# Far one-hots in a PSUM bank, and memory sums in strips of 32 output rows

### What does this kernel compute?

```
# layer 2, over 524288 edges: weights per edge, summed at the destination
e     = leaky_relu(a_src[src] + a_dst[dst], 0.2)
alpha = softmax of e over the edges with the same dst
agg   = segment_sum(h[src] * alpha, dst)          # 4 heads x 4 experts, then gates and experts

# layer 8, per token and head: product keys pick 16 of 16384 rows
final_scores, final_indices = _pk(x, Wq_pk, pk_keys)      # 8 heads x 16 rows a token
k = einsum('bnhk,bnhkd->bnhd', kv_scores, keys_table[ind])
v = einsum('bnhk,bnhkd->bnhd', kv_scores, values_table[ind])
out = causal attention of q over k, v, times Wo
```

### What does the change do?

In the edge loop the far one-hots `is_high` move from SBUF to one PSUM bank; the selected destination scores, which had a bank for each batch parity, share one bank. In the memory layer the weights become the stationary operand and the gathered row of 256 values the moving one. Each token's weights stand in 8 columns of a 32-column strip whose other columns are zero; the four tokens of a round write to four strips of 32 PSUM rows, and four rounds accumulate into the same bank. ScalarE then copies the 128 x 256 sums to SBUF, TensorE transposes them in two halves, and ScalarE places them into the key and value tiles. The tiles `work` now lie in `same`, with waits that keep them apart, to make room.

```diff
-                is_high = [sbl(f"is_high{k}", [P, BATCH, FAR]) for k in range(2)]
...
-                look, ad_bank = core.bank[4:6], core.bank[6:8]
+                look, ad_bank = core.bank[4:6], core.bank[6]
+                is_high = [core.bank[7][:, k * BATCH * FAR:(k + 1) * BATCH * FAR].rearrange("p (c h) -> p c h", h=FAR)
+                           for k in range(2)]
...
                             if half == 0:
-                                pe.wait_ge(s_feat, START + m * FEAT + 2)
+                                pe.wait_ge(s_feat, START + m * FEAT + FEAT + 2)
...
-    QUARTERS = 4
+    QUARTERS = 8
...
+    STRIP = 32
+    TURNS = STRIP // H
+    BATCHES = ROUNDS // TURNS
+    KEEP_AT, FLIP_AT = 0, 1
...
-            work = [sb(f"work{p}", [P, NK]) for p in range(2)]
+            work = [same[:, :, :].rearrange("p k c -> p (k c)")[:, p * NK:(p + 1) * NK] for p in range(2)]
...
-            mix = [sb(f"mix{b}", [P, QTOKENS, H]) for b in range(2)]
+            mix = [sb(f"mix{b}", [P, QROUNDS, GROUP, STRIP]) for b in range(2)]
+            summed = sb("summed", [P, KV])
...
+                    shape = [P, QROUNDS // TURNS, GROUP, H]
+                    now = weightT[:, q * QTOKENS:(q + 1) * QTOKENS].rearrange("p (a b j) -> p b a j", b=TURNS, j=GROUP)
+                    for b in range(TURNS):
+                        dve.tensor_tensor(mix[Q % 2][:, b:QROUNDS:TURNS, :, b * H:(b + 1) * H],
+                                          now[:, b, :, :].unsqueeze(3).to_broadcast(shape),
+                                          head_mask[:, :].unsqueeze(1).unsqueeze(1).to_broadcast(shape), ALU.mult
+                                          ).then_inc(s_mix, 1)
...
+                def keep(n):
+
+                    act.wait_ge(s_acc, START + (n + 1) * TURNS + RING)
+                    if n:
+                        act.wait_ge(s_qw, START + q_uses["flip", n - 1] + 1)
+                    act.activation(summed[:, :], kv_bank[:, 0:KV], ACT.Copy).then_inc(s_kept, 1)
+
+                def place_sums(n):
+
+                    T, many = n // BATCHES, TURNS * GROUP
+                    act.wait_ge(s_qw, START + q_uses["flip", n] + 1)
+                    first = n % BATCHES * many
+                    at = k_place(T) * P + first
+                    for to, half, done in ((kT[:, :, at:at + many], 0, s_kc), (vT[:, :, first:first + many], 1, s_vc)):
+                        last = act.activation(to.rearrange("p h (b j) -> p j b h", j=GROUP),
+                                              q_bank[:, half * P:(half + 1) * P].rearrange("p (j b h) -> p j b h", j=GROUP, h=H),
+                                              ACT.Copy).then_inc(done, 1)
...
+                def flip(n):
+
+                    pe.wait_ge(s_kept, START + n + 1)
+                    q_free("flip", n)
+                    for half in range(2):
+                        last = pe.transpose(q_bank[:, half * P:(half + 1) * P], summed[:, half * P:(half + 1) * P],
+                                            core.ident[:, :])
+                    last.then_inc(s_qw, 1)
...
                     if k % QROUNDS == 0:
-                        pe.wait_ge(s_kc, START + Q)
-                        pe.wait_ge(s_vc, START + Q)
-                        pe.wait_ge(s_mix, START + Q + 1)
+                        pe.wait_ge(s_mix, START + 2 + (Q + 1) * TURNS)
+                    if k % TURNS == 0:
+                        pe.wait_ge(s_kept, START + T * BATCHES + k // TURNS)
                     pe.wait_ge(s_land[k % RING], (T0 + T) * (ROUNDS // RING * GROUP * 16) + (k // RING + 1) * (GROUP * 16))
                     for j in range(GROUP):
-                        token = (k * GROUP + j) % QTOKENS
-                        at = token * H
-                        w = mix[Q % 2][:, token, :]
-                        pe.matmul(kv_bank[:, at:at + H], ring[k % RING][:, j, 0:D], w, start=True, stop=True)
-                        at += QTOKENS * H
-                        last = pe.matmul(kv_bank[:, at:at + H], ring[k % RING][:, j, D:KV], w, start=True, stop=True)
+                        last = pe.matmul(kv_bank[j * STRIP:(j + 1) * STRIP, 0:KV], mix[Q % 2][:, k % QROUNDS, j, :],
+                                         ring[k % RING][:, j, :], start=(k % TURNS == 0), stop=(k % TURNS == TURNS - 1))
                     last.then_inc(s_acc, 1)
```

More of the change, by code:

```diff
@@ L1640, in exponents @@
                             base = m * FEAT + 2 * FEAT
-                            ad = ad_bank[k][:, 0:BATCH * HEADS].rearrange("p (c h) -> p c h", h=HEADS)
+                            ad = ad_bank[:, 0:BATCH * HEADS].rearrange("p (c h) -> p c h", h=HEADS)
                             dve.wait_ge(s_gs[k], (m - k) * (BATCH * 8) + BATCH * 16)
@@ L1729, in _ @@
                                 mask(m, m, half)
-                        exponents(0, 0)
+                            if m == 0:
+                                exponents(0, 0)
                         messages(0, 0, True)
@@ L1803, in select @@
                                 at = (half * HALF + c) * HEADS
-                                last = pe.matmul(ad_bank[k][:, at:at + HEADS],
+                                last = pe.matmul(ad_bank[:, at:at + HEADS],
                                                  masked[c * P // GROUP][:, c * P % GROUP:c * P % GROUP + P],
@@ L1957, in memory_and_tropical @@
     CANDS_AT = {6: 0, 19: 1}
+    ranked_at = sorted(RANK_AT)
     FINAL_AT = {7: 0, 10: 1, 13: 2, 16: 3, 20: 4, 21: 5, 23: 6, 24: 7}
+    final_at = sorted(FINAL_AT)
     WEIGH_AT, WEIGHED_AT, TURN_AT, ROWS_AT = 25, 26, 27, 28
@@ L2010, in memory_and_tropical, with batch_of @@
         q_use("norm", 0), q_use("pk", 0, 0), q_use("pk", 0, 1)
+    def batch_of(slot, k, offset):
+        n = slot * BATCHES + k // TURNS - 1
+        return n if k % TURNS == offset and 0 <= n < NT * BATCHES else None
     for slot, k in mem_rounds():
+        if batch_of(slot, k, FLIP_AT) is not None:
+            q_use("flip", batch_of(slot, k, FLIP_AT))
         if k in QUERY_AT and slot >= 1:
@@ L2165, in memory_and_tropical @@
         s_wt, s_wexp, s_rows, s_mix = sem("weigh"), sem("weigh_exp"), sem("rows_ready"), sem("mix_ready")
-        s_acc, s_kc, s_vc = sem("accumulated"), sem("k_copied"), sem("v_copied")
+        s_acc, s_kc, s_vc, s_kept = sem("accumulated"), sem("k_copied"), sem("v_copied"), sem("sums_kept")
         s_land = core.memory_gathered[0:RING]
@@ L2244, in rank @@
                         dve.max_index(place[:, p, h, 0:8], best[:, p, h, 0:8], sims[p]).then_inc(s_rank, 1)
+                    dve.wait_ge(s_final, START + (T * H + sum(at < ranked_at[i] for at in FINAL_AT)) * FINAL)
                     for p in range(2):
-                        dve.match_replace(work[p][:, :], best[:, p, h, 0:8], sims[p], LOWEST).then_inc(s_rank, 1)
+                        dve.match_replace(work[p], best[:, p, h, 0:8], sims[p], LOWEST).then_inc(s_rank, 1)
                     dve.wait_ge(s_rank, START + base + 6)
                     for p in range(2):
-                        dve.max(best[:, p, h, 8:16], work[p][:, :]).then_inc(s_rank, 1)
+                        dve.max(best[:, p, h, 8:16], work[p]).then_inc(s_rank, 1)
                     dve.wait_ge(s_rank, START + base + 8)
                     for p in range(2):
-                        dve.max_index(place[:, p, h, 8:16], best[:, p, h, 8:16], work[p][:, :]).then_inc(s_rank, 1)
+                        dve.max_index(place[:, p, h, 8:16], best[:, p, h, 8:16], work[p]).then_inc(s_rank, 1)
                     dve.wait_ge(s_rank, START + base + 10)
@@ L2298, in finals @@
                     dve.wait_ge(s_final, START + base + 6)
+                    dve.wait_ge(s_rank, START + (T * H + sum(at <= final_at[h] for at in RANK_AT)) * RANK)
                     dve.tensor_tensor(same[:, :, :], places[:, :].unsqueeze(1).to_broadcast([P, K, CAND]),
@@ L2334, in mix_quarter @@
                         dve.wait_ge(s_acc, START + (Q - 1) * QROUNDS + RING)
-                    dve.tensor_tensor(mix[Q % 2][:, :, :],
-                                      weightT[:, q * QTOKENS:(q + 1) * QTOKENS].unsqueeze(2).to_broadcast([P, QTOKENS, H]),
-                                      head_mask[:, :].unsqueeze(1).to_broadcast([P, QTOKENS, H]), ALU.mult).then_inc(s_mix, 1)
+                    shape = [P, QROUNDS // TURNS, GROUP, H]
[5 more added lines that the diff above has]
+                                          ).then_inc(s_mix, 1)
                 def find_top(T, h):
@@ L2472, in _ @@
                 if NT:
+                    for b in range(2):
+                        dve.memset(mix[b][:, :, :, :], 0.0).then_inc(s_mix, 1)
+                    dve.wait_ge(s_mix, START + 2)
                     prepare(0)
@@ L2513, in weigh_exp @@
                     act.activation(weight[:, :, :], weight[:, :, :], ACT.Exp).then_inc(s_wexp, 1)
[L2515 to L2525, removed]
+                def keep(n):
```

(28 more changed lines are left out.)

### What did one profiled run look like?

How to read it: one execution, slowest core, us unless ns; L and a number is a source line. 1 busy time by engine, 2 the same in 40 slices (tenths; PEclk the granted TensorE clock), 3 DMA queues, 4 the chain that set the end, 5 groups by cost and what they waited for, 6 DMA issues and landing times. The chain is left out here.

```text
span 27799.5 us, 373742 instructions
## 1 busy us (share of the span) xinstructions
PE 22252.2 (80%) x110888; PEld 18756.6 (67%) x110888; DVE 18389.6 (66%) x38886; ACT 10973.8 (39%) x18916; POOL 16581.7 (60%) x12518
## 2 busy tenths in 40 slices
PE   8968888888888886444698885888876988957998
PEld 6757777777777774112487773778754887837888
DVE  5546666666666663896777774877756787744443
ACT  2336666666666652354223332233332233330000
POOL 2238888888888861000477770777743777716776
PEclk9979999999999987555555556555555555565555
DMA  0012212222222210000132220222211332303333
GB/s 23 11 33 37 37 37 37 37 37 37 37 37 37 37 27 21 6 1 8 56 90 86 86 84 20 87 87 86 86 54 47 90 88 85 88 22 93 103 103 96
DMA packets 673580, 1509.56 MB, mean 54 GB/s; under 512 B 224402, under 2 KB 301207, under 8 KB 671388
## 3 DMA queue, kind: packets, MB, share of 16 engines
q0 software_dynamic: 524288, 1116.47, 16.6%
q1 hardware_dynamic: 148252, 380.32, 4.1%
HBM read 1482.72 MB, written 6.95 MB: 54 GB/s over the span
## 5 line engine op out<-in xcount | busy, mean ns | idle before, releaser
L2219 POOL DMA_INDIRECT fm_ring<-in_table,fm_rowsT x8192 | 8769.2, 1070 | 3573.4 <-issue 2390.6
L1569 POOL DMA_INDIRECT f_from_src<-source_table,f_src_row x4096 | 7148.7, 1745 | 1331.0 <-issue 1313.0
L1819 PE MATMUL bank<-f_spread,f_is_low 128*128 128x320 f32 x32768 | 5501.8, 331 | 1174.9 <-DVE f_spread L1701 1174.0
L2414 DVE SCALAR_TENSOR_TENSOR fm_acc<-fm_spread,fm_wt,fm_acc 128x1024 f32<-128x1024 f32 x4064 | 5002.6, 1282 | 1881.7 <-ACT fm_spread L2570 1733.6
L1819 PEld LDWEIGHTS bank<-f_spread,f_is_low 128*128 128x128 f32 x32768 | 5316.5, 206 | 1237.8 <-issue 1237.8
L2733 PEld LDWEIGHTS bank<-fm_mix,fm_ring 128*128 128x128 f32 x16384 | 4449.0, 321 | 1064.4 <-DMA fm_ring<-in_table,fm_rowsT 452.7
L2733 PE MATMUL bank<-fm_mix,fm_ring 128*128 128x8 f32 x16384 | 4386.1, 341 | 381.3 <-DMA fm_ring<-in_table,fm_rowsT 337.0
L2735 PE MATMUL bank<-fm_mix,fm_ring 128*128 128x8 f32 x16384 | 4574.0, 353 | 0.0
L2735 PEld LDWEIGHTS bank<-fm_mix,fm_ring 128*128 128x128 f32 x16384 | 4322.2, 322 | 0.0
L1755 ACT ACTIVATE f_is_low<-f_apart,f_one 128x512 fp32r<-128x512 f16 x4096 | 2963.6, 724 | 2222.6 <-PE bank L1819 1782.2
L2570 ACT ACTIVATE fm_spread<-bank 128x512 f32<-128x512 f32 x4096 | 2218.5, 594 | 3092.4 <-PE bank L2779 2222.8
(11 more groups left out here) (388 smaller groups left out, 26190.5 us busy)
## 6 DMA issues: line engine op xcount, KB each, us to landing
f_low_row<-dst_bits SPq DMA_DIRECT2D x256, 512.0 KB
f_high_row<-dst_bits SPq DMA_DIRECT2D x256, 512.0 KB
fm_ring<-in_table,fm_rowsT POOLq DMA_INDIRECT x8192
g_adj<-in_adj SPq DMA_DIRECT2D x64, 1024.0 KB, 5.2
f_from_src<-source_table,f_src_row POOLq DMA_INDIRECT x4096
fm_stacked<-fm_parts SPq DMA_DIRECT2D x96, 64.0 KB, 2.0
f_w<-in_experts_w SPq DMA_DIRECT2D x4, 1152.0 KB
out<-x_resident SPq DMA_DIRECT2D x1, 4096.0 KB, 16.2
```

What stands on the lines that cost most here:

```text
L1569: pool.indirect_dma_start(out=from_src[k][:, c, :], out_offset=None, in_=scratch[0][:, :], in_offset=bass.IndirectOffsetOnAxis(ap=src_row[ ...
L1819: last = pe.matmul(region(b), is_low[r][:, b * P:(b + 1) * P], spread[c // TOGETHER % 2][:, q, c % TOGETHER, :, :].rearrange("p h f -> p ( ...
L2219: pool.indirect_dma_start(out=ring[k % RING][:, j, :], out_offset=None, in_=io["table"][:, :], in_offset=bass.IndirectOffsetOnAxis(ap=rows ...
L2414: dve.scalar_tensor_tensor(out=acc[w % 2][:, cc, :], in0=spread[n % AHEAD][:, :], scalar=wt[:, c, d:d + 1], in1=acc[w % 2][:, cc, :], op0= ...
```

### What were the times without the change?

| | |
|---|---|
| Time, median of 3 (range) | 27763.92 us (27752.24 to 27786.66) |
| Profiled execution: its own time, span | 27801.31 us, 27799.5 us |
| Busy: PE, PEld, DVE, ACT, POOL | 22252.2, 18756.6, 18389.6, 10973.8, 16581.7 us |
| Edge gathers, POOL L1569, x4096 | 7148.7 us busy, mean 1745 ns |
| Spread products, DVE L1701, x2048 | 2934.7 us busy, mean 1483 ns |
| Near one-hots for the look-up, DVE L1621, x4096 | 1683.4 us busy, mean 481 ns |
| Memory gathers, POOL L2219, x8192 | 8769.2 us busy, mean 1070 ns |
| Memory sums, PE L2733 and L2735, x16384 each | 4386.1 and 4574.0 us busy, means 341 and 353 ns |

### Faster or slower?

The kernel now needs 6.7% less time.

The kernel now takes 25,906.12 us (median of four runs, 25,856.55 to 25,911.29) against 27,763.44 us before; the ratio is 0.9326, with a 95% interval of 0.931 to 0.9342. That is 1,857 us less. The profiled executions differ by 27,799.5 - 25,854.7 = 1,944.8 us, and two stretches of the traces hold it. The edge loop, from its first to its last matmul, fell from 8,469.6 to 7,087.1 us (1,382 us). The four memory stages, from first to last gather, fell from 3,060.3, 3,057.8, 3,060.0 and 2,618.7 us to 2,870.3, 2,868.4, 2,878.0 and 2,609.0 us (571 us together).

A forecast was written before the change was run, and what follows sets the result against it. The prediction took TensorE to become the edge loop's bound in place of GpSimd, which stayed nearly full in the memory stages beside the tropical layer; 27.76 - 0.90 (loop) - 0.60 (memory) = 26.26 ms, range 25,850 to 26,850 us.

The forecast's parts named there:

- the spread products no longer hold up GpSimd's gathers: Edge loop: with far one-hots in PSUM, a product reads one SBUF operand and its hold on gathers was expected to go.
- GpSimd set the pace of the loop before: Edge loop before: GpSimd's 16 gathers and their gaps were said to fill the window, 33.15 us a batch.
- the 28.6 us a batch: Edge loop: TensorE's batch without its waits for the spread, 33.15 - 4.6 us, expected to become the bound.
- a gain of 0.90 ms in the loop: Edge loop: 29.6 us a batch with 1 us of uncovered waits, 3.5 us off each of 256 batches.
- The hold of the near one-hots: Edge loop: 16 near one-hots a batch at 0.48 us still hold gathers, 7.7 us of GpSimd's expected 27.7 us.
- 0.60 ms: Three memory stages beside the tropical layer: gain counted out of 0.79 ms of GpSimd's waits for TensorE's memory sums.
- a VectorE close behind: Memory stages: VectorE, its mix products cut into smaller pieces, was the reason to count 0.60 of 0.79 ms.
- two of up to 0.64 us a token against four of 0.35 us: Memory sums on TensorE: new form's two 256-column matmuls against four before, less if the four strips overlap.
- The feared cost of copying and transposing the sums: Memory layer: about 1.3 us for each of 512 batches, part of a slower case of 28.4 ms; chance of slower 0.04.

### Why was the prediction right, and where it was too small?

The way and the range held, the range narrowly: 26,260 us was forecast, with 25,850 to 26,850 as the range, and 25,906 us measured, 56 us above its lower end. The edge loop gave about half as much again as forecast, the memory layer a little less.

**The main cause is that the spread products no longer hold up GpSimd's gathers in the edge loop.** With the far one-hots in PSUM, a product reads one operand from SBUF instead of two; its own duration stayed (1,483 to 1,478 ns), but the mean gather fell from 1,745 to 1,267 ns, and the loop from 8,470 to 7,087 us. The loop's change alone took the kernel from 27,760 to 26,396 us. With only the far one-hots put back in SBUF, and the rest of the change kept, gathers went back to 1,744 ns and the time to 27,217 us.

The Trainium skill, in "SBUF — State Buffer", section "Who interferes with whom", says that a VectorE instruction with two SBUF inputs contends with a GpSimd instruction that reads SBUF, and that one with at most one SBUF input, outside the two-port modes, does not. The traces agree for the spread product, 1,744 ns a gather with two SBUF inputs against 1,269 ns with one.

**That GpSimd set the pace of the loop before was right.** The wait for its gathers passed through VectorE's exponents (the scores that the gathered rows go into) to TensorE, as the group of those scores shows from 3,000 to 9,000 us before:

```profile
L1648 DVE TENSOR_TENSOR f_score<-f_from_src,bank 128x64 f32<-128x64 f32 x181 | 40.0, 221 | 1785.0 <-DMA f_from_src<-source_table,f_src_row 1785.0
```

Over the whole loop that wait fell from 2,516.4 to 7.1 us. With six more gathers in each batch of the changed kernel the loop grew again, from 27.7 to 31.4 us a batch.

**That TensorE is the next bound was right, but the 28.6 us a batch that it was given was the step that failed.** The prediction held what is left of TensorE's batch without its waits for the products to be fixed; that gave a gain of 0.90 ms in the loop where 1.36 ms came. Part of the 28.6 us was matmuls at the lower clock. Over the loop the busy time of the matmuls that read the products fell from 5,501.8 to 4,934.8 us, 567 us or 2.2 us a batch, with the same 32,768 matmuls; the granted clock rose from 0.91 to 1.00. Without those 2.2 us the floor is 26.4 us; the waits that stay are 362 us over 256 batches (360.2 for the near one-hots), 1.4 us, together 27.8 us against 27.7 measured. That the lower clock followed from waiting is shown by slowing GpSimd alone, with the six more gathers a batch: TensorE then waited 787 us for products that still read PSUM, and its clock fell to 0.94. The mean of 331 ns beside a median of 309 ns for the same matmuls was there to be seen in the trace of before.

**The hold of the near one-hots was set too high.** Near one-hots, which VectorE makes for the look-up, were expected to hold gathers for their full VectorE time, 7.7 us a batch; after the change the mean gather of 1,267 ns against a median of 944 puts all that still holds them at 16 x 0.32 = 5.2 us. GpSimd then needs 24.8 us a batch, well below TensorE, so this did not move the forecast.

**The memory layer came out a little smaller than said, and part of its price held by luck.** Forecast were 0.60 ms, out of 0.79 ms of GpSimd's waits for the sums, less something for a VectorE close behind. The waits of the three stages beside tropical work were 631 us, not 790: they had been scaled up from a stretch that holds more of them. Of the 631 us all but 66 went, and the three spans fell by 561 us; GpSimd's gathers and the gaps between them then filled 1,978 of 2,000 us, so no VectorE close behind took anything. The two errors nearly cancelled. In all, the memory change alone gave 530 us, and 490 us on top of the loop's change. GpSimd's wait for the sums fell from 640.8 to 66.3 us over four stages, and the last stage, where it hardly waited, gained only 10 us. The large fact is what did not come: TensorE's busy time on the sums fell from 8,960 to 2,000 us, with 322 us of new transposes, about 6,640 us less in all, and bought half a millisecond, since GpSimd's gathers (about 1.39 us each with the gap between them, in three of the four stages) set the pace of those stages before and after. The prediction compared matmuls by their length, two of up to 0.64 us a token against four of 0.35 us, which counts the overlap of neighbours twice. By busy time the four took 1.09 us a token (8,960 us over 8,192 tokens), and two of 256 columns without strips would have taken about 1.07 us, an estimate from 25.7 us for 48 such matmuls before. With the strips they took 0.24 us (2,000 us over 8,192 tokens), and 0.27 us in a round at the lower clock (1.08 us for four tokens). The Trainium skill, in "TensorEngine Tiling (Array Packing)", section "Key Properties", says that different tiles can run weight loads and matmuls in parallel, and the trace agrees: eight matmuls of one round, 0.39 us each, took 0.64 us. So the saving of TensorE's time seems to rest on that overlap; the new form without it was not tried.

**The feared cost of copying and transposing the sums did not show.** The memory sums on TensorE waited only 39 us in all for ScalarE's copies, and GpSimd's wait for TensorE shrank although the transposes were added.

### What carries over to other kernels?

An instruction can hold up another engine without being slow itself: where gathers issued by GpSimd vary between 0.95 and 6.8 us, lay them in time beside VectorE's instructions, and move one of two SBUF operands to PSUM where an instruction coincides with the long ones. When a wait of TensorE is taken away, do not take the rest of its time as fixed: compare the mean of its matmuls with their median and the granted clock first, because the matmuls behind each wait may have run at the lower clock, as 32 of them did here in 6.46 instead of 4.93 us. And before an engine's work is cut, check whether it or another engine sets the pace: about 6,640 us less TensorE time bought about 500 us.

### What did the runs show of the hardware that was not expected?

A gather does not always pay the whole of the VectorE work that it meets: before the change one gather took 6.79 us beside four products in a row, but the gather that began 0.45 us into two products in a row (2.89 us from 5012.36) took only 1.86 us and the next 1.10.

```profile
5012.81 1.86 POOL L1569 DMA_INDIRECT f_from_src<-source_table,f_src_row  x1 [0.30 <-issue]
5014.98 1.10 POOL L1569 DMA_INDIRECT f_from_src<-source_table,f_src_row  x1 [0.31 <-issue]
```

With the far one-hots back in SBUF, a gather that began 0.69 us before two products (2.88 us from 5013.10), beside the last near one-hots, was held through both:

```profile
5012.41 4.39 POOL L1569 DMA_INDIRECT f_from_src<-source_table,f_src_row  x1 [0.30 <-issue]
```

In the memory stages VectorE's running maxima, which also read two large operands from SBUF, hold gathers too: before the change two of them in a row (2.48 us from 15003.21) went with a gather of 1.86 us from 15003.46, as long as the one beside two products. What decides whether a gather is held to the end was not tried.

TensorE's loss from waiting was larger than the waits alone suggest: over the loop before, 1,174 us of waiting for the products came with 567 us of slower matmuls behind them.
